# First cross-attention: context and output products of a tile's two batches in the two column halves of the array

### What does this kernel compute?

```python
def _L0_xattn_ref(x, context, Wq, Wkv, Wout, b_out, g):
    ...
    q = jnp.einsum('oc,bcn->bon', Wq, x)
    kv = jnp.einsum('oc,bcn->bon', Wkv, context)
    k, v = jnp.split(kv, 2, axis=1)
    ...
    q = jax.nn.softmax(split_heads(q), axis=-2) * scale
    k = jax.nn.softmax(split_heads(k), axis=-1)
    v = split_heads(v)
    ctx = jnp.einsum('bhdn,bhen->bhde', k, v)
    out = jnp.einsum('bhde,bhdn->bhen', ctx, q)
    ...
    out = jnp.einsum('oc,bcn->bon', Wout, out) + b_out[None, :, None]
    mean = jnp.mean(out, axis=1, keepdims=True)
    var = jnp.var(out, axis=1, keepdims=True)
    return (out - mean) * jax.lax.rsqrt(var + 1e-05) * g
```

### What was edited?

G of both batches is one event: their products alternate, batch 0 into partitions 0 to 63 and batch 1 into partitions 64 to 127 of the bank. One eviction takes both contexts to `x_gt`, whose second half of partitions now holds batch 1; the folded weight `x_u` is therefore set up in both halves. M stays once per batch and reads its half of the rows. OUT of both batches is one event too: the block `x_m` shrinks from 128 to 64 columns per batch, without the zero half (and its initial clearing), and each batch writes its half of the output bank. OUT moves to the start of the next turn, the second M later in the turn, and the lists of all engines are changed to suit. Semaphore counts follow (one count per tile where there were two).

```diff
@@ -182,7 +182,7 @@
             x_wo = sb("x_wo", [P, 4, S])
             x_woc = sb("x_woc", [P, 4, S])
             x_wos = sb("x_wos", [P, 4])
-            x_u = sb("x_u", [64, XH * S])
+            x_u = sb("x_u", [P, XH * S])
             x_bg = sb("x_bg", [P, 2])
             x_bc = sb("x_bc", [P, 1])
             x_blk = sb("x_blk", [P, P])
...
@@ -200,8 +200,8 @@
             x_qmx = sb("x_qmx", [P, 2, 2 * XH])
             x_qs = sb("x_qs", [P, 2, 2 * XH])
             x_qr = sb("x_qr", [P, 2, 2 * XH])
-            x_gt = sb("x_gt", [64, 2, 512])
-            x_m = sb("x_m", [P, 4, 2, P])
+            x_gt = sb("x_gt", [P, 512])
+            x_m = sb("x_m", [P, 4, 2, S])
             x_oc = sb("x_oc", [P, DM])
             x_sq = sb("x_sq", [P, DM])
             x_sd = sb("x_sd", [P, DM])
...
@@ -1081,12 +1081,12 @@
                 out.append((kind.rstrip("0123456789"), unit, age))
             return out
 
-        X_PE = x_order("QT0' K3' KT2' M1'' Q3' KT3' QT1' OUT1'' KT4' XT''' QT2' KT5' Q0 QT3' KT6' VAR'' K0 KT7' "
-                     "QT4' Q1 G0' Q2 QT5' M0' KT0 K1 QT6' G1' QT7' KT1 K2 OUT0' ")
-        X_DVE = x_order("qs0' kn0' qm1' kz'' qs1' y''' m0'' kn1' sm0' bn''' qm2' kn2' xn''' qs2' sm1' kn3' m1'' "
+        X_PE = x_order("OUT0'' QT0' K3' KT2' Q3' KT3' QT1' KT4' XT''' QT2' KT5' Q0 QT3' KT6' VAR'' K0 KT7' "
+                     "QT4' Q1 QT5' G0' Q2 KT0 M0' K1 QT6' QT7' M1' KT1 K2 ")
+        X_DVE = x_order("qs0' kn0' qm1' kz'' qs1' y''' m0'' kn1' sm0' m1'' bn''' qm2' kn2' xn''' qs2' sm1' kn3' "
                      "qm3' qs3' sm2' sm3' xl''' qm0 ")
-        X_ACT = x_order("gt1'' qe1' kc1' qc7'' ke4' ke5' qe2' qc0' kc2' ke6' ke7' ch xhi kc3' qe3' qc1' kc4' "
-                     "xh''' qc2' kc5' sq'' qc3' kc6' ln'' qc4' oc'' kc7' rd'' gt0' ke0 ke1 qc5' qe0 qc6' ke2 "
+        X_ACT = x_order("qe1' kc1' qc7'' ke4' ke5' qe2' qc0' kc2' ke6' ke7' ch xhi kc3' qe3' qc1' kc4' "
+                     "xh''' qc2' kc5' sq'' qc3' kc6' ln'' qc4' oc'' kc7' rd'' qc5' gt0' ke0 ke1 qe0 qc6' ke2 "
                      "kc0 ke3 ")
         X_POOL = x_order("xl2 cl en4' en5' en6' en7' r'' en0 rs'' en1 en2 cp'' en3 ")
 
...
@@ -1117,8 +1117,9 @@
             for h in range(XH):
                 r0 = 64 * (h % 2)
 
-                last = nc.tensor.matmul(pb[h % 2][0:64, (h // 2) * S:(h // 2 + 1) * S], x_wv[r0:r0 + 64, h // 2, :],
-                                        x_woc[r0:r0 + 64, h // 2, :], start=True, stop=True)
+                for c0 in (0, 64):
+                    last = nc.tensor.matmul(pb[h % 2][c0:c0 + 64, (h // 2) * S:(h // 2 + 1) * S],
+                                            x_wv[r0:r0 + 64, h // 2, :], x_woc[r0:r0 + 64, h // 2, :], start=True, stop=True)
             last.then_inc(xs["u"], 1)
             pe.wait_ge(xs["w2"], 32)
             pe.wait_ge(A["s_out"], 32)
...
@@ -1177,31 +1178,34 @@
                                                    ident[:, :])
                     last.then_inc(xs["qt"], 1)
                 elif kind == "G":
-                    wait(pe, xs["ekt"], 8 * q + 7 + u)
-                    wait(pe, xs[f"ctin{u}"], 16 * (q + 1))
+                    wait(pe, xs["ekt"], 8 * q + 8)
+                    for b in range(2):
+                        wait(pe, xs[f"ctin{b}"], 16 * (q + 1))
+                    wait(pe, xs["sd"], q)
+                    for n in range(4):
+                        for b in range(2):
+                            last = nc.tensor.matmul(XB["gm"][64 * b:64 * b + 64, :], x_ct[:, b, n, :], x_ekT[:, b, n, :],
+                                                    start=n == 0, stop=n == 3)
+                    last.then_inc(xs["g"], 1)
+                elif kind == "M":
                     if u == 0:
-                        wait(pe, xs["sd"], q)
+                        wait(pe, xs["gt"], q + 1)
                     else:
                         wait(pe, xs["mr"], 2 * q + 1)
+                    r = slice(64 * u, 64 * u + 64)
                     for n in range(4):
-                        last = nc.tensor.matmul(XB["gm"][0:64, :], x_ct[:, u, n, :], x_ekT[:, u, n, :],
-                                                start=n == 0, stop=n == 3)
-                    last.then_inc(xs["g"], 1)
-                elif kind == "M":
-                    wait(pe, xs["gt"], 2 * q + u + 1)
-                    for n in range(4):
-                        last = nc.tensor.matmul(XB["gm"][:, n * P:(n + 1) * P], x_gt[0:64, u, n * P:(n + 1) * P],
-                                                x_u[0:64, n * P:(n + 1) * P], start=True, stop=True)
+                        last = nc.tensor.matmul(XB["gm"][:, n * P:(n + 1) * P], x_gt[r, n * P:(n + 1) * P],
+                                                x_u[r, n * P:(n + 1) * P], start=True, stop=True)
                     last.then_inc(xs["m"], 1)
                 elif kind == "OUT":
-                    wait(pe, xs["mr"], 2 * q + u + 1)
-                    wait(pe, xs["qcp"], 8 * q + 7 + u)
-                    if u == 0:
-                        wait(pe, xs["osq"], q)
-                        wait(pe, xs["oc"], q)
+                    wait(pe, xs["mr"], 2 * q + 2)
+                    wait(pe, xs["qcp"], 8 * q + 8)
+                    wait(pe, xs["osq"], q)
+                    wait(pe, xs["oc"], q)
                     for n in range(4):
-                        last = nc.tensor.matmul(XB["out"][:, :], x_m[:, n, u, :], x_q[:, u, n, :],
-                                                start=(u == 0 and n == 0), stop=(u == 1 and n == 3))
+                        for b in range(2):
+                            last = nc.tensor.matmul(XB["out"][64 * b:64 * b + 64, :], x_m[:, n, b, :], x_q[:, b, n, :],
+                                                    start=n == 0, stop=n == 3)
                     last.then_inc(xs["out"], 1)
                 elif kind == "VAR":
                     wait(pe, xs["osq"], q + 1)
...
@@ -1266,24 +1270,24 @@
                     nc.scalar.activation(x_e[:, rows, :], x_e[:, rows, :], ACT.Exp).then_inc(xs["qexp"], 1)
                 elif kind == "kc":
                     wait(act, xs["kt"], 8 * q + u + 1)
-                    wait(act, xs["g"], 2 * (q - 1) + b + 1)
+                    wait(act, xs["g"], q)
                     nc.scalar.activation(x_ekT[:, b, :, s * P:(s + 1) * P],
                                          XB["kt"][:, :].rearrange("p (n d) -> p n d", n=4), ACT.Copy).then_inc(xs["ekt"], 1)
                 elif kind == "qc":
                     wait(act, xs["qt"], 8 * q + u + 1)
-                    wait(act, xs["out"], 2 * (q - 1) + b + 1)
+                    wait(act, xs["out"], q)
                     nc.scalar.activation(x_q[:, b, :, s * P:(s + 1) * P],
                                          XB["qt"][:, :].rearrange("p (h n) -> p h n", h=4), ACT.Copy).then_inc(xs["qcp"], 1)
                 elif kind == "gt":
-                    wait(act, xs["g"], 2 * q + u + 1)
-                    wait(act, xs["m"], 2 * (q - 1) + u + 1)
-                    nc.scalar.activation(x_gt[0:64, u, :], XB["gm"][0:64, :], ACT.Copy).then_inc(xs["gt"], 1)
+                    wait(act, xs["g"], q + 1)
+                    wait(act, xs["m"], 2 * q)
+                    nc.scalar.activation(x_gt[:, :], XB["gm"][:, :], ACT.Copy).then_inc(xs["gt"], 1)
                 elif kind == "oc":
-                    wait(act, xs["out"], 2 * q + 2)
+                    wait(act, xs["out"], q + 1)
                     wait(act, xs["y"], q)
                     nc.scalar.activation(x_oc[:, :], XB["out"][:, :], ACT.Identity, bias=x_bc[:, 0:1]).then_inc(xs["oc"], 1)
                 elif kind == "sq":
-                    wait(act, xs["out"], 2 * q + 2)
+                    wait(act, xs["out"], q + 1)
                     wait(act, xs["var"], q)
                     nc.scalar.activation(x_sq[:, :], XB["out"][:, :], ACT.Square, bias=x_bc[:, 0:1]).then_inc(xs["osq"], 1)
                 elif kind == "ln":
...
@@ -1348,16 +1352,14 @@
                     wait(dve, xs["mr"], 2 * q)
                     nc.vector.reciprocal(x_krz[:, :], x_kz[:, :]).then_inc(xs["krz"], 1)
                 elif kind == "m":
-                    if isinstance(q, int) and q == 0:
-                        dve.wait_ge(xs["zero"], 1)
                     wait(dve, xs["m"], 2 * q + u + 1)
                     wait(dve, xs["krz"], q + 1)
-                    wait(dve, xs["out"], 2 * (q - 1) + u + 1)
+                    wait(dve, xs["out"], q)
                     bank = XB["gm"][:, :].rearrange("p (h o) -> p h o", h=4)
                     for h in range(2):
                         r = slice(64 * h, 64 * h + 64)
                         last = nc.vector.scalar_tensor_tensor(
-                            x_m[r, :, u, 64 * u:64 * u + 64], bank[r, :, 64 * h:64 * h + 64], XD ** -0.5,
+                            x_m[r, :, u, :], bank[r, :, 64 * h:64 * h + 64], XD ** -0.5,
```

(13 more changed lines are left out.)

### Where does the old version spend its time?

One profiled execution on the slowest core, in us unless ns is written; L12 is line 12 of the kernel. 1 busy time (PEld: TensorE's weight loads), 2 busy tenths in 40 slices (PEclk: granted clock), 3 DMA queues, 4 the chain that ended last, 5 costly groups with the idle time before them and its releaser, 6 DMA issues. The chain is left out here.

```text
span 2400.0 us, 34599 instructions
## 1 busy us (share of the span) xinstructions
PE 2289.1 (95%) x12210; PEld 1833.6 (76%) x12210; DVE 1206.0 (50%) x2052; ACT 780.5 (33%) x1475; POOL 765.6 (32%) x709
## 2 busy tenths in 40 slices
PE   8999999997999989998999999998899999999989
PEld 6888888875555557886788888887788888888867
DVE  3445544447677633334444444556345454544456
ACT  2233223223677731222322223332232233323321
POOL 4122222203333335444222222211443433333233
PEclk9999999998999999999999999999889999999989
DMA  4222222211000113311221222121121212211120
GB/s 160 80 66 60 76 79 79 57 45 32 18 18 11 64 70 123 105 52 54 81 80 50 67 75 78 56 53 49 59 80 54 57 48 79 67 43 53 53 75 36
DMA packets 120546, 152.43 MB, mean 64 GB/s; under 512 B 16272, under 2 KB 67984, under 8 KB 119952
## 3 DMA queue, kind: packets, MB, share of 16 engines
q1 hardware_dynamic: 120464, 151.33, 21.5%
HBM read 124.02 MB, written 27.26 MB: 63 GB/s over the span
## 5 line engine op out<-in xcount | busy, mean ns | idle before, releaser
L263 PE MATMUL banks<-xTh,wh 128*128 128x512 f32 x1024 | 418.7, 409 | 8.8 <-DVE xTl L1887 7.4
L265 PE MATMUL banks<-xTh,wl 128*128 128x512 f32 x1024 | 404.7, 395 | 0.0
L264 PE MATMUL banks<-xTl,wh 128*128 128x512 f32 x1024 | 403.6, 394 | 0.0
L263 PE MATMUL banks<-woh,oth 128*128 128x512 f32 x768 | 315.6, 411 | 23.3 <-DVE otl L874 16.4
L264 PE MATMUL banks<-wol,oth 128*128 128x512 f32 x768 | 302.5, 394 | 0.0
L961 POOL TENSOR_TENSOR sc_sb<-sc_sb,rs 128x512 f32<-128x512 f32 x96 | 104.3, 1090 | 621.1 <-DVE rs L837 621.1
L265 PE MATMUL banks<-woh,otl 128*128 128x512 f32 x768 | 302.1, 393 | 0.0
L880 DVE TENSOR_TENSOR X<-banks,X 128x512 f32<-128x512 f32 x192 | 132.7, 691 | 324.3 <-PE banks L265 323.9
L693 ACT ACTIVATE q_sb<-banks 128x512 f32<-128x512 f32 x192 | 114.5, 597 | 400.6 <-PE banks L265 400.6
L263 PEld LDWEIGHTS banks<-xTh,wh 128*128 128x128 f32 x1024 | 195.6, 191 | 51.0 <-issue 9.2
L265 PEld LDWEIGHTS banks<-xTh,wl 128*128 128x128 f32 x1024 | 194.9, 190 | 44.0
(11 more groups left out here) (208 smaller groups left out, 4039.9 us busy)
## 6 DMA issues: line engine op xcount, KB each, us to landing
raw<-in_a_in SPq DMA_DIRECT2D x144, 256.0 KB, 2.9
raw<-in_a_out SPq DMA_DIRECT2D x96, 256.0 KB, 2.7
turned<-pq SPq DMA_DIRECT2D x384, 64.0 KB, 2.0
pt<-turned SPq DMA_DIRECT2D x96, 256.0 KB, 2.9
f_q<-in_f_q SPq DMA_DIRECT2D x21, 512.0 KB, 3.9
f_s<-in_f_s SPq DMA_DIRECT2D x21, 512.0 KB, 5.3
X<-in_x SPq DMA_DIRECT2D x1, 2048.0 KB, 10.5
x_craw<-in_ctx SPq DMA_DIRECT2D x8, 256.0 KB, 2.7
```

What stands on the lines that cost most here:

```text
L263: nc.tensor.matmul(out, w_hi, x_hi, start=start, stop=False)
L264: nc.tensor.matmul(out, w_hi, x_lo, start=False, stop=False)
L265: return nc.tensor.matmul(out, w_lo, x_hi, start=False, stop=stop)
```

### How fast was the old version?

| | us |
|---|---|
| median of 3 timed executions | 2397.24 |
| lowest, highest | 2396.45, 2406.7 |
| profiled execution | 2401.77 |
| its span | 2400.0 |

### What happened to the run time?

The edit hardly moved the run time (-0.42%).

The changed kernel took 2390.11 us (median of 12 executions, 2385.6 to 2397.98); the kernel before took 2399.33 us beside it (12 executions). The ratio is 0.9958, with a 95% interval of 0.994 to 0.9975: 9 us less, where 38 were forecast, and outside the forecast range of 2342 to 2384 us.

A forecast was written before the change was run, and what follows sets the result against it. TensorE was taken to bound the 33.1 us turn; 6.2 to 7.0 us less work on it would give turns of about 28 us, 5.1 us less. Over 7.5 turns that is 38 us, giving 2359 us, range 2342 to 2384.

The forecast's parts named there:

- TensorE bounds the steady turn: In the steady turn of 33.1 us TensorE is busy throughout, so time taken off it shortens the turn until another engine binds.
- The two column halves run at once: Context and output products: two products take 3.5 to 4.0 us for 7.1, saving 6.2 to 7.0 us of TensorE a tile.
- One eviction less on ScalarE: In each turn one eviction of 0.59 us goes, leaving ScalarE 25.3 us of work.
- A turn of about 28 us: Steady turn: two engines at 25 us and TensorE at 26.5 interleave imperfectly, so about 28 us, 5.1 us less.
- The drain gets longer by a few microseconds at most.: End of the stage: batch 0's output moves into the next turn, lengthening the drain by a few microseconds at most.
- The rival: Context and output products: column halves of float32 products do not overlap, passes still take 16 slots; no separate chance given.
- The wait of about 1 us a turn: Steady turn: added to the rival, TensorE waits about 1 us for the single context eviction, giving 2405 us.
- The sum: Whole stage: 7.5 turns counted, as fill and drain gain less, at 5.1 us each: 38 us, giving 2359 us.

### Why was the prediction right in its direction and wrong in its size?

**TensorE bounds the steady turn (one tile, from a context product to the next) before the change.** Right. Before, TensorE is busy for all 33.06 us; taking 2.7 us off ScalarE's work there, by leaving out the logarithm and its table loads, left the turn at 33.06 us and the kernel at a ratio of 1.0 (0.9984 to 1.0016). What was drawn from it, that time taken off TensorE shortens the turn until another engine binds, did not hold: no engine binds the new turn.

**The two column halves run at once and save 6 to 7 us of TensorE's time a tile.** Right. Sixteen passes for both batches take 3.65 us, where eight passes for one took 3.6, and TensorE's busy time in a turn fell from 33.1 to 26.8 us (forecast 26.5). The Trainium skill, TensorE: Matmul & The Clock Gate, section Part 3: Packing small matmuls - row/col tiling, says that products in different column groups run concurrently at nearly the cost of one; the trace agrees.

**One eviction less on ScalarE.** Right, 25.1 us busy for 25.3 forecast.

**A turn of about 28 us, because two engines at 25 us and one at 26.5 us don't interleave perfectly.** This is the step that failed. It took the turn from the busy times and put 1.5 us on for the waits, a term that it drew from no row. The measured turn at full clock is 31.94 us, 5.2 us above the busiest engine. It is a loop through three engines: the context product, its eviction, an exponential, a key transpose, the first M, its scaling, a minimum, six ScalarE instructions, the output product, and so on to the key eviction that the next context product needs. Both products are on it, and so is a long row of small steps that the change leaves as long as they were. That this loop holds the turn, and no engine's work, is shown by three measurements. With the context product's passes grouped by batch, so that its halves overlap less, that product took 1.74 us longer and the turn 1.75 us longer, although TensorE stood idle for over 5 us of each turn. With 2.7 us of ScalarE's work left out, the turn stayed at 31.95 us. And with two, then three instructions moved in the engines' lists and no work changed, it fell to 30.93 and 30.43 us. Before the change the 33.06 us of TensorE work covered all this; once it was down to 26.8 us, the order of the lists set the turn, only 1.1 us below. Over seven turns that is 7 or 8 us.

**The clock, which the prediction left out.** With TensorE waiting, the granted clock fell below full in most turns (five of seven, at 0.90 and 0.95 as means of a turn, where the kernel before had 1.00), and such turns took 32.7 to 34.4 us. The seven turns together took 229.79 us; at full clock they would have taken an estimated 6 x 31.94 + 30.76 = 222.4 us. So about 7 us are in turns with a lowered clock, nearly all that the shorter loop gained, and seven turns ended 0.5 us below those of before. That the clock is the whole cause of those 7 us was not tried by itself. What the traces show is that the turn with a mean clock of 0.95 has transposes of 1.09 us for 0.66 right on the loop, and that the same turn, the sixth, took 33.38 us at 0.95 in the changed kernel and 31.85 us at 1.00 when one VectorE maximum was moved, an edit that left the turn at full clock as it was.

**"The drain gets longer by a few microseconds at most."** Wrong in sign. From the last tile's context product to its variance product the kernel took 28.29 us before and 18.02 us after: 10.3 us less, and the forecast had the drain gain less than a turn. Up to the last output product it is 10.7 us less. Of that, 6.6 us are for the second context product and the first output product, which no longer stand between. The other 4.1 us, an estimate from the rows, are not for the halves: before, ScalarE converted two weight tiles of the feed-forward block ahead of the last eviction of queries, so that the last output product waited 5.01 us; the change moved that conversion behind the eviction, which the prediction did not count. No run moved it alone. Behind the variance product 1.9 us of the stage's gain are lost again in the next block's first products, where the granted clock is 0.61 for 5 us.

**The rival.** That the halves would not overlap did not come about. The wait of about 1 us a turn that was priced with it came about in a larger form: TensorE idles for 5.2 us of each turn, for the most part behind evictions of keys and queries.

**The sum.** 38 us were 7.5 turns of 5.1 us. Measured: seven turns of 1.1 us at full clock, less 7 us for the clock, and 10.3 us in the drain, 10.8 us in the stage. Of these, 7.5 us are left at the end of the feed-forward block behind it. The medians differ by 9.2 us, and their interval allows 6 to 14 us.

The main cause of the outcome: the change takes 6.3 us of TensorE's work off each turn of 33.06 us, but a chain of waits through three engines that is 31.94 us long, with both products on it, takes over at once, and the turns with a lowered clock cost what it had left, 7 us in all; only the drain is clearly shorter, by 10.3 us, and about 4.1 us of that come from a moved weight conversion.

### What carries over to other kernels?

When an engine is busy for all of a steady turn, its busy time hides how long the turn's chain of waits is. Before forecasting a gain from less work on that engine, walk one turn back from an instruction to itself in the next turn through waits and the engines' lists; if that loop is nearly as long as the turn, the gain is the difference, whatever the engines' busy times say. Where two ways through such a loop are within a few tenths of a microsecond, shortening one alone can gain no more than that difference, so an experiment that shortens only one doesn't rule the loop out. Here the faster products gave 1.1 us a turn with the lists as the change had them, and 2.6 us with three entries moved. And when a diff also moves another block's work, as the weight conversion here, price that by itself, or it is taken for the effect of the main idea.

The Trainium skill, TensorEngine Tiling (Array Packing), section PSUM Bottleneck, says that packing speeds up TensorE and not the emptying of PSUM. The trace agrees: TensorE's work in a turn fell by 6.3 us and ScalarE's by 0.8 us. But ScalarE's work was not the limit here, as 2.7 us less of it brought no shorter turn.

### What did the runs show of the hardware that was not expected?

Passes in one column half can start ahead of earlier ones in the other. With eight passes of batch 0 ahead of eight of batch 1 in the program, all sixteen took 5.39 us: the records show a start every 0.43 us from 745.37 us, then pairs of starts from 747.11 us on, and single ones again from 748.88 us, 12 slots in place of 16 with four of them shared. The records don't name a pass's half; that the pairs are one pass of each is read from the starts. The Trainium skill, TensorE: Matmul & The Clock Gate, section Part 3: Packing small matmuls - row/col tiling, says that matmuls start and end strictly in program order. By these starts the measurement differs: in program order the ninth pass could share a slot with the eighth at most, which makes 15 slots or 6.4 us.

Changing between the full array and its column halves cost no more than 0.05 us: from the start of the packed output product to the next full-array transposes it is 3.59 us for eight slots, and 3.54 us for the eight passes on the full array before.
